# Self-attention of a fused decoder layer: key-value latents written three times side by side, one product with stacked weight halves in place of three

## The chip, the cores and the metric

One core of one Trainium2 chip runs the whole kernel in a single launch. The metric is the device time in microseconds (us). The engines are named as in the profile: PE is TensorE's matrix multiply and PEld its weight load, DVE is VectorE, ACT is ScalarE, POOL is GpSimd, SP is SyncE, which issues the DMAs here.

## The reference

Sixteen batch rows of 256 tokens with 256 features pass through three blocks with residuals: a self-attention with latents and three branches, a cross-attention over 77 context tokens, and a feed-forward with quantised activations. The change touches the self-attention alone. Cut to that:

```python
nq  = _rms(x @ w_cq, g_qnorm)                    # 96 query latents
q_nope, q_rope = nq @ w_dq_nope, _rope(nq @ w_dq_rope)
gate = softmax((x @ w_gate).mean(axis=1))
ckv = _rms(x @ w_ckv, g_kvnorm)                  # 32 key-value latents
k_nope = ckv @ w_dk_nope                         # 16 heads x 32
v1     = ckv @ w_dv                              # 16 heads x 32
k_rope = _rope(x @ w_krope / N_HEAD)
idx = sort(top_k(x @ w_imp, 64))                 # 64 selected tokens
ks, vs = sel @ w_selk, sel @ w_selv              # branch "selected"
kw, vw = x @ w_wink, x @ w_winv                  # branch "window"
a1 = attn(q, [k_nope, k_rope], v1, causal)       # branch "base"
out = (g0 * a1 + g1 * attn(q, ks, vs) + g2 * attn(q, kw, vw, causal)) @ w_proj
```

## The kernel before

The kernel runs self-attention for all 16 rows, then cross-attention, then the feed-forward. Every engine has its own program; semaphores tie them together, and each engine works strictly in the order in which its program is written.

In self-attention a period c stands for one batch row, and is cut into 16 slots h, one for each head (`period` in every engine's block, L679 for PE). In slot h PE makes the task of the slot, then the scores of head h (`scores`, L629), then the steps of the slot (`PE_STEPS`, L286), and in odd slots the value products of two earlier heads (`values`, L654). The steps of slots 1 to 15 prepare the next row while this one's heads run: "xnT" (the normed row, transposed) in slot 2, "lat" in 3, "srow" in 4, "proj" of the row before and "nT" in 6, "krope" and "rank" in 7, "gate" in 8, "selT" in 9, "value2" in 11, "value0" in 12, "value1" in 13, "value3" in 14 and "value4" in 15. A task (g, n) makes a part of the queries and keys of head group g; slots 0 to 7 make groups 2 and 3 of this row, slots 8 to 15 groups 0 and 1 of the next one. The product of the key-value latents with the key weights is in n = 1, so in slots 1, 5, 9 and 13 (L572); that with the value weights is in value2 and value3 (L551); the products with the query weights are in n = 2 and 3 (L578, L580).

Products of float32 numbers that must be precise are made of 16-bit halves: a number is kept as an upper half and a lower one, and `product` (L470) adds three matmuls, upper x upper, upper x lower, lower x upper. Weights are split once at the start: ACT writes the upper halves (L707), DVE the lower ones (L915), as soon as all loads have landed (`SETUP`, L223); all engines begin once a few early loads are there (`EARLY`, L222). The loads are issued by SP, one after another (L399 to L411).

The latents of a row go this way: ACT normalises them in slot 4 (`normed_latents`, L794, four copies into nlat), PE transposes them in slot 6 (`latent_transposes`, L507, two transposes of 128 columns: 96 query latents and 32 key-value latents together), ACT writes the upper halves with the gain (L763), DVE the lower halves (L1002). The weights w_q, w_kn and w_v1 have 128 rows, with zeros in the rows of the other kind of latents.

What follows on the engines in slots 6 and 7: on DVE the counts of `chosen_columns` (L962), the rope products of task (3, 3) (L984 to L986), the maxima of head 7 (`maxima`, L1061 to L1066) and the rope products of krope (L984); on ACT the exponentials of head 6 (`exps`, L809) and their upper halves (`uppers`, L817). DVE's order in a slot is: the normalisation of a pair of heads in even slots (L1075 to L1083), the task, the maxima, the steps. ACT's order is: exponentials and upper halves of the head before, then the tasks' copies and the steps; in slot 1 it also writes xn for the next row (`norm`, L713). PE's scores of head h wait until ACT has the exponentials of head h - 2 (L635).

Of the kernel before, what the change touches and what calls it, by code (L numbers as in the profile page):

```python
# [16 lines left out]
ALU = mybir.AluOpType  # L17
# [7 lines left out]
P = 128  # L25
# [83 lines left out]
def self_attention(nc, io, x1_dram, ident, hmax):  # L109
# [4 lines left out]
    with ExitStack() as ctx:  # L114
# [9 lines left out]
                eng.sem_inc(s.sem, s.first)  # L124


        w_lat = sb("w_lat", [P, CT, LC])
        w_imp = sb("w_imp", [P, CT, P])

# [8 lines left out]
        w_winv = halved("w_winv", [P, CT, HEADS * VD])  # L138
        w_selv = halved("w_selv", [P, CT, HEADS * VD])
        w_q = halved("w_q", [P, GROUPS * PARTS * P])  # L140
        w_kn = halved("w_kn", [P, GROUPS * P])
        w_v1 = halved("w_v1", [P, HEADS * VD])
        w_kr = halved("w_kr", [P, CT, 2 * P])
        w_proj = sb("w_proj", [P, GROUPS, C])
        g_lat = sb("g_lat", [P, 1])
        rope_k = sb("rope_k", [P, 2, T])
        rope_q = sb("rope_q", [P, 2, T])
        maskb = sb("maskb", [P, 2 * P], BF16)
# [17 lines left out]
        lat = sb("lat", [P, TT, LC])  # L166
        ms = sb("ms", [P, TT, 2])
        rlat = sb("rlat", [P, TT, 2])
        nlat = sb("nlat", [P, TT, P])
        nT2 = both_rows("nT", [P, T])  # L170
        scol = sb("scol", [P, TT])
        cnt = sb("cnt", [P, TT])
        chosen = sb("chosen", [P, TT])
# [41 lines left out]
        for tile, name, room in ((w_kr, "w_kr", "PT"), (w_win, "w_win", "PH"), (w_kn, "w_kn", "st1"),  # L215
                                 (w_q, "w_q", "st1"), (w_sel, "w_sel", "PT"), (w_v1, "w_v1", "Pr"),
                                 (w_winv, "w_winv", "Pr"), (w_selv, "w_selv", "PT")):
            flat_ = [t[:, :] if len(t.shape) == 2 else t[:, :, :].rearrange("p a b -> p (a b)") for t in tile]
            size, at = flat_[0].shape[1], taken.get(room, 0)
            to_halve.append((name, flat_, rooms[room][:, at:at + size]))  # L220
            taken[room] = at + size
        EARLY = 16 * len(early) + 2  # L222
        SETUP = 16 * (len(loads) + len(to_halve)) + 14  # L223
        WEIGHTS_NEEDED = {"krope": 1, (0, 0): 2, (0, 1): 3, (0, 2): 4, (0, 3): 5, "value2": 6, "value0": 7, "value4": 8}
        HALVED_IN = {6: (0, 2), 8: (2, 4), 9: (4, 5), 10: (5, 7), 11: (7, 8)}

# [165 lines left out]
        @block.sync  # L392
        def _(sp):
            prime(sp, *s_group)
            def load(r, tile, sig):
                sp.dma_start(tile[:, :, :], io["x"][bass.ds(r, 1)].rearrange(
                    "o (i p) c -> p (o i) c", p=P)).then_inc(sig.sem, 16)

            load(0, xin, s_x)  # L399
            for tile, name in early:  # L400
                dst = tile[:, :] if len(tile.shape) == 2 else tile[:, :, :]
                sp.dma_start(dst, io[name]).then_inc(s_early.sem, 16)
            for name, _, room in to_halve:
                src = io[name]
                sp.dma_start(room, src if len(src.shape) == 2 else src.rearrange("p a b -> p (a b)"))\
                    .then_inc(s_w.sem, 16)
            for tile, name in loads:
                src = io[name]
                dims = len(tile.shape)
                dst = tile[:, :] if dims == 2 else tile[:, :, :] if dims == 3 else tile[:, :, :, :]  # L410
                sp.dma_start(dst, src).then_inc(s_w.sem, 16)  # L411

            def transpose(r, h):

                s_pl.wait_ge(sp, r, h + 1)
                s_pv.wait_ge(sp, r, h + 1 - RING)
                n = nth_head(r, h) % RING
                sp.dma_start_transpose(PT[:, n, :, :], halves_of(r, h).rearrange("p a b -> p (a b)"))\
                    .then_inc(s_pt[n // 2].sem, 16)

            def group(r, g):

                s_s.wait_ge(sp, r, GROUP * (g - 1), 1 if g < 2 else 0)
                s_rot.wait_ge(sp, r, 1 + 3 * (g + 1))
                s_copy.wait_ge(sp, r, 3 * (g + 1))
                for j in range(GROUP):
                    for part in range(PARTS):
                        sp.dma_start(QK[PART * part:PART * (part + 1), g % 2, j, :],  # L430
                                     st[PART * j:PART * (j + 1), g % 2, part, :])\
                            .then_inc(s_group[g % 2].sem, 16)

            def period(c, par, prev, cur, nxt):
                for h in range(HEADS):
                    if h == 0 and cur:
                        group(c, 1)
                    if h == 4 and cur:
                        group(c, 2)
                    if h == 8 and cur:  # L440
                        group(c, 3)
                    if h == 12 and nxt:
                        group(c + 1, 0)
                    if h == 0 and prev:
                        transpose(c - 1, HEADS - 1)
                    if h and cur:
                        transpose(c, h - 1)
                    if h == 8:
                        if prev:
                            s_x1.wait_ge(sp, c - 1, 1)  # L450
                            sp.dma_start(x1_dram[bass.ds(c - 1, 1)].rearrange("o p c -> p (o c)"),
                                         xres[:, :, :].rearrange("p a b -> p (a b)")).then_inc(s_out.sem, 16)
                        if c + 2 < B:

                            s_xn.wait_ge(sp, c + 1, 2)
                            load(c + 2, xin, s_x)
                    if h == 12 and cur:

                        s_out.wait_ge(sp, c, 0)
                        load(c, xres, s_xres)  # L460

            periods(sp, period)
            s_out.wait_all(sp, B)

        @block.tensor
        def _(pe):
# [40 lines left out]
            def latent_transposes(r, par):  # L507
                bank = step_bank(r, "nT")
                s_nlat.wait_ge(pe, r, 4)
                for i in range(TT):  # L510
                    m = pe.transpose(bank[:, i * P:(i + 1) * P], nlat[:, i, :], ident[:, :])
                m.then_inc(s_nT_ps.sem, 1)

            def shared_key(r, par):
# [25 lines left out]
            def head_values(r, par, k):  # L540
# [3 lines left out]
                if k < 2:  # L544
                    s_low.wait_ge(pe, r, 1)
                    for c in range(CT):
                        m = product(bank, cut(xnT2[par], ALL, c, tile), cut(w_winv, ALL, c, ALL), start=(c == 0),
                                    stop=(c == CT - 1))
                elif k < 4:
                    s_low.wait_ge(pe, r, 2)  # L550
                    m = product(bank, cut(nT2[par], ALL, tile), cut(w_v1, ALL, ALL))  # L551
                else:
                    s_low.wait_ge(pe, r, 3)
                    for c in range(CT):
                        m = product(bank, cut(selT2[par], ALL, c, ALL), cut(w_selv, ALL, c, ALL),
                                    start=(c == 0), stop=(c == CT - 1))
                m.then_inc(s_v_ps.sem, 1)

            def task(r, par, g, n):
# [9 lines left out]
                                        cut(xnT2[par], ALL, c, ALL), start=(c == 0), stop=(c == CT - 1))  # L569
                elif n == 1:  # L570
                    s_low.wait_ge(pe, r, 2)
                    product(halves[:, 0, :], cut(w_kn, ALL, slice(g * P, (g + 1) * P)), cut(nT2[par], ALL, ALL))  # L572
                    for c in range(CT):
                        m = product(halves[:, 1, :], cut(w_win, ALL, c, col(0)), cut(xnT2[par], ALL, c, ALL),
                                    start=(c == 0), stop=(c == CT - 1))
                elif n == 2:
                    for part in (1, 2):
                        m = product(halves[:, part - 1, :], cut(w_q, ALL, col(part)), cut(nT2[par], ALL, ALL))  # L578
                else:
                    product(halves[:, 0, :], cut(w_q, ALL, col(0)), cut(nT2[par], ALL, ALL))  # L580
                    s_low.wait_ge(pe, r, 3)
                    for part in range(PARTS):
                        for c in range(CT):
# [115 lines left out]
        def _(act):  # L699
# [48 lines left out]
            def take(r, par, step):  # L748
# [11 lines left out]
                    copy(lat[:, :, :], in_halves(bank)[:, :, 0:LC], s_lat)  # L760
                elif step == "nT":
                    s_nT_ps.wait_ge(act, r, 1)
                    copy(nT2[par][0][:, :], bank[:, 0:T], s_nT, scale=g_lat[:, 0:1])  # L763
                elif step == "gate":
                    s_gate.wait_ge(act, r, 1)
                    act.activation(gexp[:, :], bank[:, 0:3], ACT.Exp, bias=gmax[:, 0:1],
# [27 lines left out]
            def normed_latents(r):  # L794
                s_root.wait_ge(act, r, 2)
                for i in range(TT):
                    for n, (a, z) in enumerate(((0, QL), (QL, QL + KVL))):
                        copy(nlat[:, i, a:z], lat[:, i, a:z], s_nlat, scale=rlat[:, i, n:n + 1])

            def exps(r, h):  # L800
                S = head_scores(h)
# [99 lines left out]
        def _(dve):  # L901
# [8 lines left out]
            def lower_weights(first, end):  # L910
                if first == 0:
                    dve.wait_ge(s_w.sem, SETUP)
                for n, (_, tile, room) in list(enumerate(to_halve))[first:end]:
                    dve.wait_ge(s_upper.sem, n + 1)
                    dve.scalar_tensor_tensor(tile[1], room, WSCALE, tile[0], ALU.mult, ALU.subtract)\  # L915
                        .then_inc(s_lower.sem, 1)

# [71 lines left out]
            def take(r, par, step):  # L989
# [9 lines left out]
                    importance_ranks(r)  # L999
                elif step == "nT":  # L1000
                    s_nT.wait_ge(dve, r, 1)
                    dve.scalar_tensor_tensor(nT2[par][1][:, :], bank[:, 0:T], g_lat[:, 0:1], nT2[par][0][:, :],  # L1002
                                             ALU.mult, ALU.subtract).then_inc(s_low.sem, 1)
                elif step == "rank":
                    pick_columns(r)
# [1120 lines left out]
```

## Time and profile before

| | us |
|---|---|
| median of 3 runs | 2022.94 (2016.79 to 2023.33) |
| profiled execution, its own time | 2019.72 |
| its span | 2017.9 |
| granted TensorE clock over the span | 0.92 |
| PE busy in the span | 1665.1 (83%) |
| PEld busy | 1318.9 (65%) |
| DVE busy | 1427.3 (71%) |
| ACT busy | 1298.5 (64%) |
| POOL busy | 939.6 (47%) |

The page also cuts the span into 40 slices; self-attention fills the first 23 or so, and there PE is busy nine tenths or more in nearly every slice. A share of busy time is a mean over a stretch, and a matmul's end is modelled, so that starts of matmuls tell more than their durations. In the timelines a row of several instructions in a run ("x6") has the time from the first start to the last end.

### The profile page before, as it was taken

The numbers are of one execution on the slowest core, as the hardware profiler recorded it, in microseconds if no ns is written. First come the engines' busy times: TensorE is split into PE (matmuls) and PEld (weight loads), VectorE is DVE, ScalarE is ACT, GpSimd is POOL, SyncE is SP. The second block draws the span as 40 slices with busy tenths as digits, with TensorE's granted clock in tenths as the row PEclk, the third lists the DMA queues.
The fourth block names the chain that finished last, engine by engine and source line by source line (L and its number), as shares of the span: only waits on it lengthen the run. The fifth ranks groups of instructions, "written<-read, shape, count | busy, mean of one in ns | idle before, by whom it ended". The sixth has DMA issues, their size and how long they took to land. (4 is left out here: it accounts for less than half of the span.)

```text
span 2017.9 us, 48085 instructions
## 1 busy us (share of the span) xinstructions
PE 1665.1 (83%) x17408; PEld 1318.9 (65%) x17408; DVE 1427.3 (71%) x3332; ACT 1298.5 (64%) x3150; POOL 939.6 (47%) x688
## 2 busy tenths in 40 slices
PE   3899999999999999999999985577877767980039
PEld 2678777877877877877887764355555546870038
DVE  4777877787777787777787753766666654659876
ACT  3677787787787787778778762354455544569443
POOL 0466566665665665666666552344333320004530
PEclk7999999999999999999999986799999988995569
DMA  4598998899999889889989995011111132430343
GB/s 164 124 193 177 177 189 187 177 190 190 180 180 193 182 182 187 179 185 188 184 176 193 184 187 144 1 39 36 45 34 34 34 68 91 144 131 10 125 135 125
DMA packets 553277, 279.79 MB, mean 139 GB/s; under 512 B 496896, under 2 KB 509952, under 8 KB 552704
## 3 DMA queue, kind: packets, MB, share of 16 engines
q1 hardware_dynamic: 553088, 277.27, 61.0%
q8 instruction: 118, 1.93, 0.4%
q14 instruction: 71, 0.58, 0.1%
HBM read 46.23 MB, written 29.36 MB: 37 GB/s over the span
## 5 line engine op out<-in xcount | busy, mean ns | idle before, releaser
L876 POOL TENSOR_TENSOR PH<-Pr,PH 128x896 f16<-128x896 f32 x256 | 483.3, 1888 | 117.0 <-ACT PH L711 117.0
L809 ACT ACTIVATE Pr<-ps,nmax 128x256 f32<-128x256 f32 (+2 forms) x1536 | 451.8, 403 | 117.2 <-DVE nmax L1066 116.8
L641 PE MATMUL ps<-QK 96*128 96x128 f32 (+2 forms) x2048 | 500.8, 373 | 3.5 <-ACT Pr L809 2.3
L856 POOL TENSOR_TENSOR st<-rot 128x512 f32<-128x512 f32 (+1 forms) x208 | 211.6, 1018 | 371.9 <-DVE rot L986 371.9
L641 PEld LDWEIGHTS ps<-QK 96*128 96x128 f32 x2048 | 292.4, 193 | 84.3 <-issue 72.0
L711 ACT ACTIVATE PH<-Pr 128x896 f16<-128x896 f32 x256 | 243.3, 950 | 26.2 <-DMA PT<-PH 11.1
L1061 DVE TENSOR_REDUCE nmax<-ps 128x2 f32<-128x512 f32 x256 | 175.2, 684 | 66.0 <-PE ps L641 65.8
L641 PE MATMUL ps<-maskb,identb 128*128 128x128 bf16 x1024 | 185.0, 221 | 0.0
L672 PE MATMUL ps<-V_upper,PT 128*128 128x33 f16 x2048 | 168.8, 178 | 13.7 <-DMA PT<-PH 13.7
L672 PEld LDWEIGHTS ps<-V_upper,PT 128*128 128x128 f16 x2048 | 162.4, 97 | 21.3 <-issue 16.5
L1833 PE MATMUL ps<-wdT_upper,oq_upper 128*128 128x256 f16 x192 | 53.4, 278 | 142.0 <-DVE oq_lower L2027 142.0
L675 PE MATMUL ps<-V_upper,PT 128*128 128x33 f16 x2048 | 168.5, 178 | 0.0
L673 PE MATMUL ps<-V_lower,PT 128*128 128x32 f16 x2048 | 168.5, 177 | 0.0
L673 PEld LDWEIGHTS ps<-V_lower,PT 128*128 128x128 f16 x2048 | 158.3, 96 | 5.4
L675 PEld LDWEIGHTS ps<-V_upper,PT 128*128 128x128 f16 x2048 | 158.0, 96 | 0.0
L641 PEld LDWEIGHTS ps<-maskb,identb 128*128 128x128 bf16 x1024 | 101.2, 99 | 65.3 <-issue 48.9
L1866 ACT ACTIVATE q<-G,inv 128x768 int16 (+1 forms) x96 | 88.7, 933 | 81.4 <-DVE oq_lower L2027 28.5
L1394 ACT ACTIVATE PT<-ps_x 77x512 f32<-77x512 f32 x128 | 69.3, 588 | 99.8 <-PE ps_x L1360 99.8
L1346 PE MATMUL ps_x<-Kbd,q 128*128 128x308 f32 x256 | 99.6, 546 | 39.4 <-DVE P L1543 25.8
L1030 DVE SCALAR_TENSOR_TENSOR V_lower<-ps,gate,V_upper 128x512 f16<-128x512 f32 (+1 forms) x96 | 71.7, 747 | 82.8 <-ACT V_upper L787 82.6
L1483 POOL TENSOR_TENSOR P<-P,ri 128x1232 f32<-128x1232 f32 x32 | 71.9, 2248 | 95.0 <-DVE ri L1551 95.0
L1833 PEld LDWEIGHTS ps<-wdT_upper,oq_upper 128*128 128x128 f16 x192 | 19.2, 100 | 144.7 <-DVE oq_lower L2027 142.2
(248 smaller groups left out, 4611.3 us busy)
## 6 DMA issues: line engine op xcount, KB each, us to landing
QK<-st SPq DMA_DIRECT2D x768, 104.0 KB, 2.2
u_scratch<-ubuf SPq DMA_DIRECT2D x16, 768.0 KB, 3.5
ubuf<-u_scratch SPq DMA_DIRECT2D x16, 768.0 KB, 4.2
xin<-in_x SPq DMA_DIRECT2D x16, 256.0 KB, 3.4
PT<-PH SPq DMA_TRANSPOSE x256, 3.9
x_residual<-in_x SPq DMA_DIRECT2D x16, 256.0 KB, 3.4
x_scratch<-x_residual SPq DMA_DIRECT2D x16, 256.0 KB, 3.0
x<-x_scratch SPq DMA_DIRECT2D x16, 256.0 KB, 2.6
```

Source lines behind the costliest of these rows:

```text
L641: return pe.matmul(out, left, right, start=start, stop=stop, skip_group_check=True)
L672: pe.matmul(to, up, VU[par][:, tile, h, :], start=first, stop=False, skip_group_check=True)
L673: pe.matmul(to[:, 0:VD], up, VL[par][:, tile, h, :], start=False, stop=False, skip_group_check=True)
L675: m = pe.matmul(to, low, VU[par][:, tile, h, :], start=False, stop=n == len(pieces) - 1, skip_group_check=True)
L711: act.activation(out, src, ACT.Copy, scale=scale).then_inc(sig.sem, 1)
L809: m = act.activation(Pr[:, h % 2, to:to + width], S[:, 64 + at:64 + at + width], ACT.Exp, bias=nmax[:, h % 2, c:c + 1])
L856: pool.tensor_tensor(out, rot1[:, k % 2, :, 0:width], rot2[:, k % 2, :, 0:width], ALU.add)\
L876: pool.tensor_tensor(both[:, 1, :], Pr[:, h % 2, :], both[:, 0, :], ALU.subtract)\
L1061: dve.tensor_reduce(m[:, 0:2], both(S1, T, T + KEEP), AX.X, ALU.max, negate=True)\
L1346: m = pe.matmul(bank(r, 2 * f + n)[:, 0:4 * CTX], q2[r][:, f, i * P:(i + 1) * P], Kbd[r][:, f, 4 * n:4 * n + 4, :].rearrange("p a b -> p ( ...
L1833: pe.matmul(out, left[0], right[0], start=start, stop=False)
L1866: act.activation(out, src, ACT.Copy, scale=inv[:, stage:stage + 1]).then_inc(sig.sem, 1)
```

## The change

The key-value latents are kept apart from the query latents and stacked three times. `normed_latents` writes the 32 key-value latents three times side by side, so nlat has 96 + 96 columns. `latent_transposes` makes four transposes into 96 rows each, where there were two into 128. ACT writes the upper halves of the 96 stacked rows (kvT) in one activation more, ahead of that for the query latents; DVE replaces the third 32 rows by the lower halves in one operation more. The key and value weights are loaded three times under one another, their second 32 rows are replaced by the lower halves; so the rows are upper, lower, upper against upper, upper, lower of the latents, and one matmul of 96 rows gives the sum of the three. The query products take 96 rows in place of 128. Three small loads of the stacked gain come ahead of the weights, and w_kn and w_v1 are loaded by three DMAs of 32 rows each.

```diff
-        w_kn = halved("w_kn", [P, GROUPS * P])
-        w_v1 = halved("w_v1", [P, HEADS * VD])
+        w_kn = sb("w_kn_stacked", [KV3, GROUPS * P], FP16)
+        w_v1 = sb("w_v1_stacked", [KV3, HEADS * VD], FP16)
+        g_kv = sb("g_kv", [KV3, 1])
-        nlat = sb("nlat", [P, TT, P])
-        nT2 = both_rows("nT", [P, T])
+        nlat = sb("nlat", [P, TT, QL + KV3])
+        nT2 = both_rows("nT", [QL, T])
+        kvT = [sb("kvT_%d" % r, [KV3, T], FP16) for r in range(2)]
...
-        EARLY = 16 * len(early) + 2
-        SETUP = 16 * (len(loads) + len(to_halve)) + 14
+        EARLY = 16 * (len(early) + 3) + 2
+        SETUP = 16 * (len(loads) + len(to_halve) + 4) + 14
...
+            for n in range(3):
+                sp.dma_start(g_kv[n * KVL:(n + 1) * KVL, :], io["g_lat"][QL:P, :]).then_inc(s_early.sem, 16)
             for name, _, room in to_halve:
                 src = io[name]
+                if name in ("w_kn", "w_v1"):
+                    for n in range(3):
+                        sp.dma_start(room[n * KVL:(n + 1) * KVL, :], src[QL:P, :]).then_inc(s_w.sem, 16)
+                    continue
...
             def latent_transposes(r, par):
                 bank = step_bank(r, "nT")
                 s_nlat.wait_ge(pe, r, 4)
-                for i in range(TT):
-                    m = pe.transpose(bank[:, i * P:(i + 1) * P], nlat[:, i, :], ident[:, :])
+                for at, part in ((0, slice(0, QL)), (T, slice(QL, QL + KV3))):
+                    for i in range(TT):
+                        m = pe.transpose(bank[0:QL, at + i * P:at + (i + 1) * P], nlat[:, i, part], ident[:, :])
                 m.then_inc(s_nT_ps.sem, 1)
...
-                    m = product(bank, cut(nT2[par], ALL, tile), cut(w_v1, ALL, ALL))
+                    m = pe.matmul(bank, kvT[par][:, tile], w_v1[:, :], start=True, stop=True)
...
-                    product(halves[:, 0, :], cut(w_kn, ALL, slice(g * P, (g + 1) * P)), cut(nT2[par], ALL, ALL))
+                    pe.matmul(halves[:, 0, :], w_kn[:, g * P:(g + 1) * P], kvT[par][:, :], start=True, stop=True)
...
-                        m = product(halves[:, part - 1, :], cut(w_q, ALL, col(part)), cut(nT2[par], ALL, ALL))
+                        m = product(halves[:, part - 1, :], cut(w_q, slice(0, QL), col(part)), cut(nT2[par], ALL, ALL))
...
                 elif step == "nT":
                     s_nT_ps.wait_ge(act, r, 1)
-                    copy(nT2[par][0][:, :], bank[:, 0:T], s_nT, scale=g_lat[:, 0:1])
+                    act.activation(kvT[par][:, :], bank[0:KV3, T:2 * T], ACT.Copy, scale=g_kv[:, 0:1])
+                    copy(nT2[par][0][:, :], bank[0:QL, 0:T], s_nT, scale=g_lat[0:QL, 0:1])
...
                 for i in range(TT):
-                    for n, (a, z) in enumerate(((0, QL), (QL, QL + KVL))):
-                        copy(nlat[:, i, a:z], lat[:, i, a:z], s_nlat, scale=rlat[:, i, n:n + 1])
+                    copy(nlat[:, i, 0:QL], lat[:, i, 0:QL], s_nlat, scale=rlat[:, i, 0:1])
+                    copy(nlat[:, i, QL:QL + KV3].rearrange("p (n d) -> p n d", n=3),
+                         lat[:, i, QL:QL + KVL].unsqueeze(1).to_broadcast([P, 3, KVL]), s_nlat, scale=rlat[:, i, 1:2])
...
+                    if name in ("w_kn", "w_v1"):
+                        tile, room = [t[SECOND] for t in tile], room[SECOND]
                     dve.scalar_tensor_tensor(tile[1], room, WSCALE, tile[0], ALU.mult, ALU.subtract)\
                         .then_inc(s_lower.sem, 1)
...
                 elif step == "nT":
                     s_nT.wait_ge(dve, r, 1)
-                    dve.scalar_tensor_tensor(nT2[par][1][:, :], bank[:, 0:T], g_lat[:, 0:1], nT2[par][0][:, :],
+                    dve.scalar_tensor_tensor(kvT[par][THIRD, :], bank[THIRD, T:2 * T], g_kv[THIRD, 0:1],
+                                             kvT[par][THIRD, :], ALU.mult, ALU.subtract)
+                    dve.scalar_tensor_tensor(nT2[par][1][:, :], bank[0:QL, 0:T], g_lat[0:QL, 0:1], nT2[par][0][:, :],
                                              ALU.mult, ALU.subtract).then_inc(s_low.sem, 1)
```

Here KV3 is 96, KVL 32, QL 96, and SECOND and THIRD are rows 32 to 63 and 64 to 95.

## Rows read from the trace of the kernel before

**Rows 1.** Busy time by stretches (us): time, PE, PEld, DVE, ACT, POOL, clock, DMA.
```profile
600.00:700.00 100.00, 98.42 (x1208) 80.02 (x1208) 76.17 (x208) 74.21 (x205) 60.86 (x43) 1.00 0.91 187
```
**Rows 2.** Waits of PE, 100 to 1100 us: waited for, total, times, longest.
```profile
PE ps L481 <- ACT xn L711: 18.6, 14, 1.4
```
**Rows 3.** Timeline of ACT: start, duration, instruction, [idle before <- releaser].
```profile
542.69 0.26 ACT L766 ACTIVATE gexp<-ps,gmax 128x3 f32<-128x3 f32 x1 [4.19 <-DVE gmax L1016]
...
551.13 1.76 ACT L809 ACTIVATE Pr<-ps,nmax 128x256 f32<-128x256 f32 x6 [1.67 <-DVE nmax L1066]
...
578.42 1.76 ACT L809 ACTIVATE Pr<-ps,nmax 128x256 f32<-128x256 f32 x6 [2.68 <-DVE nmax L1066]
...
582.72 0.91 ACT L711 ACTIVATE xn<-xn,rstd 128x256 f32<-128x256 f32 x2
```
**Rows 4.** Timeline of DVE in the same row.
```profile
535.44 0.28 DVE L1066 TENSOR_REDUCE nmax<-ps 128x2 f32<-128x128 f32 x1
535.81 0.69 DVE L984 SCALAR_TENSOR_TENSOR rot<-ps,rope_k 128x512 f32<-128x512 f32 x1
...
546.86 0.49 DVE L1010 SCALAR_TENSOR_TENSOR selT_lower<-ps,selT_upper 128x128 f16<-128x128 f32 x2 [1.60 <-ACT selT_upper L711]
...
573.00 1.51 DVE L1030 SCALAR_TENSOR_TENSOR V_lower<-ps,gate,V_upper 64x512 f16<-64x512 f32 x2 [2.05 <-ACT V_upper L787]
```
**Rows 5.** Timeline of DVE in slots 6 and 7.
```profile
532.21 0.48 DVE L1002 SCALAR_TENSOR_TENSOR nT_lower<-ps,g_lat,nT_upper 128x256 f16<-128x256 f32 x1
...
534.50 0.69 DVE L1061 TENSOR_REDUCE nmax<-ps 128x2 f32<-128x512 f32 x1 [0.49 <-PE ps L641]
```
**Rows 6.** Timeline of ACT in slots 4 to 7.
```profile
522.16 1.76 ACT L809 ACTIVATE Pr<-ps,nmax 128x256 f32<-128x256 f32 x6 [0.90 <-DVE nmax L1066]
...
531.70 0.47 ACT L711 ACTIVATE nT_upper<-ps,g_lat 128x256 f16<-128x256 f32 x1 [3.28 <-PE ps L511]
532.07 1.75 ACT L809 ACTIVATE Pr<-ps,nmax 128x256 f32<-128x256 f32 x6
534.34 0.95 ACT L711 ACTIVATE PH<-Pr 128x896 f16<-128x896 f32 x1 [0.52 <-DMA PT<-PH]
```
**Rows 7.** Timeline of PE; weights are 128*128 or 96*128, then the moving operand.
```profile
531.28 0.38 PE L511 MATMUL ps<-ident,nlat 128*128 128x128 f32 x2
...
554.84 0.92 PE L641 MATMUL ps<-QK 96*128 96x448 f32 x2
555.60 0.22 PE L641 MATMUL ps<-maskb,identb 128*128 128x128 bf16 x1
...
558.00 0.27 PE L472 MATMUL ps<-nT_upper,w_kn_upper 128*128 128x256 f16 x1
558.11 0.27 PE L473 MATMUL ps<-nT_lower,w_kn_upper 128*128 128x256 f16 x1
```
**Rows 8.** Latent transposes: duration min/median/max in ns, first and last start.
```profile
L511 PE MATMUL ps<-ident,nlat x32: 272/273/306, 19.7 to 1111.9; 128*128 128x128 f32 x32
```
**Rows 9.** Groups of DVE, 100 to 1100 us: busy us, mean ns of one.
```profile
L1030 DVE SCALAR_TENSOR_TENSOR V_lower<-ps,gate,V_upper 64x512 f16<-64x512 f32 x28 | 21.0, 749 | 27.3 <-ACT V_upper L787 27.1
...
L1010 DVE SCALAR_TENSOR_TENSOR selT_lower<-ps,selT_upper 128x128 f16<-128x128 f32 x28 | 6.8, 286 | 22.0 <-ACT selT_upper L711 22.0
```
**Rows 10.** DMA issues of SP at the start, in order of time.
```profile
3.30 0.43 SPq L402 DMA_DIRECT2D g_lat<-in_g_lat  x1
3.78 0.43 SPq L405 DMA_DIRECT2D PT<-in_w_kr  x1
```
**Rows 11.** Timeline of ACT at the start.
```profile
26.46 0.63 ACT L707 ACTIVATE w_kr_upper<-PT 128x512 f16<-128x512 f32 x1 [5.79 <-DMA w_proj<-in_w_proj]
```
**Rows 12.** Busy time by stretches: around one wait for xn, and in cross-attention.
```profile
509.30:512.70 3.40, 2.00 (x29) 1.69 (x28) 3.17 (x8) 3.37 (x11) 2.23 (x2) 1.00 1.23 155
...
1479.43:1482.84 3.41, 1.37 (x8) 0.70 (x6) 2.05 (x4) 2.20 (x5) 3.41 (x3) 1.00 0.02 6
1482.84:1486.25 3.41, 3.16 (x6) 2.19 (x7) 0.48 (x1) 0.10 (x1) 0.46 (x1) 0.50 0.55 174
```

More of the change, by code:

```diff
@@ L124, in prime @@
                 eng.sem_inc(s.sem, s.first)
+        KV3 = 3 * KVL
+        SECOND, THIRD = slice(KVL, 2 * KVL), slice(2 * KVL, KV3)
         w_lat = sb("w_lat", [P, CT, LC])
@@ L217, in self_attention @@
                                  (w_winv, "w_winv", "Pr"), (w_selv, "w_selv", "PT")):
+            if name in ("w_kn", "w_v1"):
+                size, at = tile.shape[1], taken.get(room, 0)
+                to_halve.append((name, [tile[:, :], tile[:, :]], rooms[room][0:KV3, at:at + size]))
+                taken[room] = at + size
+                continue
             flat_ = [t[:, :] if len(t.shape) == 2 else t[:, :, :].rearrange("p a b -> p (a b)") for t in tile]
@@ L402, in _ @@
                 sp.dma_start(dst, io[name]).then_inc(s_early.sem, 16)
+            for n in range(3):
+                sp.dma_start(g_kv[n * KVL:(n + 1) * KVL, :], io["g_lat"][QL:P, :]).then_inc(s_early.sem, 16)
             for name, _, room in to_halve:
                 src = io[name]
+                if name in ("w_kn", "w_v1"):
+                    for n in range(3):
+                        sp.dma_start(room[n * KVL:(n + 1) * KVL, :], src[QL:P, :]).then_inc(s_w.sem, 16)
+                    continue
                 sp.dma_start(room, src if len(src.shape) == 2 else src.rearrange("p a b -> p (a b)"))\
@@ L577, in task @@
                     for part in (1, 2):
-                        m = product(halves[:, part - 1, :], cut(w_q, ALL, col(part)), cut(nT2[par], ALL, ALL))
+                        m = product(halves[:, part - 1, :], cut(w_q, slice(0, QL), col(part)), cut(nT2[par], ALL, ALL))
                 else:
-                    product(halves[:, 0, :], cut(w_q, ALL, col(0)), cut(nT2[par], ALL, ALL))
+                    product(halves[:, 0, :], cut(w_q, slice(0, QL), col(0)), cut(nT2[par], ALL, ALL))
                     s_low.wait_ge(pe, r, 3)
@@ L912, in lower_weights @@
                     dve.wait_ge(s_w.sem, SETUP)
-                for n, (_, tile, room) in list(enumerate(to_halve))[first:end]:
+                for n, (name, tile, room) in list(enumerate(to_halve))[first:end]:
                     dve.wait_ge(s_upper.sem, n + 1)
+                    if name in ("w_kn", "w_v1"):
+                        tile, room = [t[SECOND] for t in tile], room[SECOND]
                     dve.scalar_tensor_tensor(tile[1], room, WSCALE, tile[0], ALU.mult, ALU.subtract)\
```

## The prediction

> **What bounds the kernel now.** I read the view by stretches first. In the self-attention stage TensorE (PE) is busy 98% of the time, VectorE (DVE) 76%, ScalarE (ACT) 74% [rows 1]. That looks like a PE bound, and it is the reading to distrust, because ends of matmuls are modelled there. The Trainium skill's page "Perfetto Trace Analysis" (section "Identifying the Most-Contended Engine") says that the busy share of matmuls does not tell how near PE is to its limit, and points to the weight loads instead; here these are at 80% [rows 1]. By the busy share the change would save all of PE's time; by that rule nothing follows yet.
>
> So next I read who waits for whom. In 1000 us PE waits 18.6 us, 14 times, once per batch row, always at the transposes of the next row's xn (slot 2), always for ACT, 1.4 us at most [rows 2]. If PE stands still once in each row, the question is what ACT was doing before that, so I follow the wait backwards through the timelines of ACT and DVE. xn was made at 582.72 by an ACT that had been busy without a gap since it waited 2.68 us for DVE's maxima of head 0 [rows 3]. DVE had worked without a gap up to those maxima since it waited 2.05 us for ACT's value4 copies (573.00) [rows 4]. ACT had those after an unbroken run behind the maxima of head 14, and so on: such handovers alternate five times, at selT, value2, value1, value4 and xn, back to DVE's krope products at 535.81. The first is shown too: DVE's maximum for the gate releases ACT at 542.69, ACT's selT_upper releases DVE at 546.86, and the maxima of head 10 release ACT at 551.13 [rows 3, 4]. Between 535.81 and 583.6 no link waits for PE. The same handovers stand in the rows before and after this one.
>
> A row therefore has two parts. From krope (slot 7) to xn and exp(1) of slot 2 (some 48 us) the ACT/DVE chain sets the time, and PE, though nearly always busy, arrives early and waits. From there to krope PE sets the time: DVE waits for PE at slot 7 [rows 5], ACT waits 3.28 us for the latent transposes [rows 6]. Rows follow one another every 72.8 us, by the first and last latent transposes, 15 rows apart [rows 8]; PE's part is the remaining 24 or so.
>
> **The change part by part.**
> *PE, removed.* In the timeline of PE one 256-column product follows the next by 0.11 us (558.00 to 558.11) [rows 7]; of 512 columns it is twice that. A row loses 2 of 3 matmuls in each of four w_kn products and two w_v1 products: 8 x 0.108 + 4 x 0.216 = 1.73 us. No row shows 16-bit weights of 96 rows. The nearest are the scores, 96 rows in float32: 2 x 448 columns take 0.76 us (554.84 to 555.60), 0.85 ns a column, and the 128-row transposes 0.11 for 128 columns (below), the same [rows 7]. So I take 96 rows to cost what 128 do; the bounds are 0 and a weight load that is not hidden, at most another 0.11 each.
> *PE, added.* Two more transposes per row. A pair of them takes 0.38 us where one takes 0.27, so the second starts 0.11 after the first [rows 7, 8]: +0.22, net -1.51 us per row.
> *Where it lies.* The w_kn products are in slots 1, 5, 9 and 13, the w_v1 products in 11 and 14. Only slot 5 (0.22) lies in PE's part; 1.51 us lie in the chain's part and turn into a longer wait of PE, before the scores of head 2 and at xn. In PE's part the 0.22 of slot 5 and the 0.22 of the transposes in slot 6 cancel: the latent transposes end when they did.
> *ACT in slot 6.* One more activation (kvT), priced like nT_upper, 0.47 us [rows 6], of which 0.37 count, because the next one starts that much later. It is put ahead of nT_upper. Queued behind it are exp(6) and the upper halves of head 6, which now wait 0.52 us for a DMA [rows 6]: covered. Without that cover it would be 0.37 per row.
> *DVE in slot 6.* It waits for both activations (+0.37) and has one more operation of 256 elements, 0.48 us like nT_lower, 0.40 of it before the next start [rows 5]. Together +0.77. The new one works on partitions 64 to 95 and nT_lower behind it starts at 0. Two V_lower on different halves of the partitions take 1.51 us, twice the mean of 0.749, while two selT_lower on the same partitions overlap by 0.08 (0.49 for 2 x 0.286) [rows 4, 9]; so I add 0.10: +0.87. The Trainium skill's page "VectorE: DVE Perf Modes" (section "Two Vector instructions with no wait between them") says why: an instruction that starts in another group of 32 partitions than the one before starts only when all before it have finished. The trace agrees with it, by those 1.51 us; without it the sum would be 1.5 us less over 15 rows.
> *Who waits for DVE.* Behind nT_lower stand the counts, the products of the last task, the maxima of head 7 and krope. The maxima wait 0.49 us for PE, and could start 0.08 before the end of what precedes them; krope starts at 535.81, where the last of the maxima ends at 535.72 and could be overlapped by 0.08 [rows 4, 5]. Cover: 0.49 + 0.08 + 0.09 + 0.08 = 0.74. So krope, the head of the chain, comes 0.87 - 0.74 = 0.13 us later, and the row with it. The two gaps are the same within 10 ns in 14 of the 16 rows. 15 rows x 0.13 = +2.0 us; bounds 0 (if the overlap holds) and 15 x 0.87 = 13.1 (no cover).
> *ACT in slot 4.* Two copies write 96 elements where they wrote 32. nT_upper writes 256 in 0.47 us, so they cost less than that more each, and 0.90 us of waiting follows [rows 6]: nothing, or up to 0.9 without that wait.
> *Start.* SP issues a DMA every 0.47 us [rows 10]. Three loads of g_kv go ahead of all weights: +1.4 us. The two pairs of extra issues for w_kn and w_v1 come while earlier, larger loads are still moving, and 128 KB less is moved; I count them at nothing. The first weights are halved when the last load has landed, after ACT waited 5.79 us [rows 11], so the +1.4 counts; bounds 0 (the DMA queues catch up) and 7 x 0.47 = 3.3. The later start of the layernorm and row 0's longer latent step lie under that wait.
> *End.* In the last row nothing follows the chain; the 0.22 of slot 5 is a gain there: -0.2.
> Sum: +2.0 + 1.4 - 0.2 = +3.2. The profiled execution took 2019.7 us (span 2017.9 and 1.8 around it), so 2022.9. The median of the three runs, 2022.9 too, is 3.2 above the profiled one, and the runs spread by 6.5, which is as much as the 0.3% (6 us) that a measurement can tell from no change.
>
> **The rivals.**
> *PE is the bound after all.* For it: 98% busy [rows 1]. Against it: the wait in each row [rows 2] and a chain with no link to PE. It would give 15 x 1.51 = 22.7 us less the start's 1.4: 2019.7 - 21.3 = 1998.
> *The clock falls (slower).* PE's freed time is idle in one place. Before xn it now stands still up to 1.4 us; with the change 1.0 to 1.3 us before the scores of head 2 and 1.5 to 1.8 after them. In cross-attention a stretch in which PE was busy 1.37 of 3.41 us was followed by one at half clock (1.2 of 2.4 GHz), while the stretch around the wait in self-attention has 2.00 busy of 3.40 and stays at full clock [rows 12]. A fall would come just as PE's part begins, and 3.41 us at half clock cost 1.7. [...] In every row: 2022.9 + 15 x 1.7 = 2048; in a third of them 2031. Against it: the scores of head 2 stand between the two waits.
> *The cover of slot 6 fails (slower).* DVE's longer step lands whole on krope: 2019.7 + 13.1 + 1.4 - 0.2 = 2034. For it: the cover, 0.74, is smaller than the step. Against it: its regularity.
> *The change does not do what it says:* 96-row products that stream more slowly would lie in the same hidden place but for the nine w_q products of slots 6 and 7, at most 9 x 0.11 x 15 = 15 us and then as the rival before. That is counted with it.
>
> **How the numbers follow.** Chain as it stands: 0.68 (2022.9, own range 2016 to 2029). Clock: 0.12. PE bound: 0.11. Cover fails: 0.09. The range 2012 to 2038 takes in the first, the last and the clock in up to nine rows (0.05): 0.82. Faster by over 0.3%: 0.11 and 0.03 of the first case; slower: 0.09, 0.10 of the clock's and 0.04 of the first; the same: 0.63.
>
> **What would show it.** PE's wait for xn and exp(0) grows from about 20 us in 1000 to some 35 to 42; PE's busy share falls by about 2 points; ACT still starts behind DVE's maxima at heads 10, 12, 14 and 0; the distance from krope to xn stays; DVE's wait of 0.49 before the maxima of head 7 is gone and krope no longer waits for PE; the last load lands about 1 us later. I am wrong if the rows get shorter by about 1.5 us, if a granted clock below 1.00 appears inside the rows, or if krope comes much more than 0.13 us later after the latent transposes.

## The result and the profile after

The changed kernel takes 2066.57 us (median of 5 runs, 2060.76 to 2069.11) where the kernel before takes 2022.94 in the same session. The ratio is 1.0217, 95% interval 1.0197 to 1.0238: 44 us slower, far outside the range that was predicted. The profiled execution took 2063.01 us, with a span of 2061.1.

Busy time by stretches of the changed kernel, the columns as in [rows 1]:
```profile
600.00:700.00 100.00, 91.45 (x1130) 73.07 (x1127) 77.12 (x217) 78.65 (x216) 61.87 (x44) 1.00 0.92 176
100.00:1100.00 1000.00, 934.45 (x11317) 743.55 (x11318) 751.87 (x2038) 751.88 (x2052) 592.68 (x411) 0.99 0.94 178
```
TensorE (PE) lost 7 points of its busy share in the stretch of [rows 1], where some 2 had been expected from the shorter products; over the 1000 us it lost 4.3, from 97.7% to 93.4%. In these 1000 us the trace has 11317 matmuls, where the kernel before has 11900; the removed products explain little of that, since the changed kernel with its time restored (below) has 11773. Less work is done per time: the rows themselves got longer. What PE now waits for is in its waits from 100 to 1100 us (who waited, for whom: total, times, longest):
```profile
PE ps L688 <- DMA PT<-PH: 42.5, 35, 4.4
PE ps L496 <- ACT xn L727: 13.5, 12, 1.4
PE ps L487 <- ACT st L727: 5.8, 13, 0.9
PE ps L657 <- ACT Pr L827: 4.0, 8, 0.5
```
The wait for xn, the only one of weight in [rows 2], even became smaller. New is the first line: the value products wait 35 times, 42.5 us in all, for the DMAs that transpose the halved probabilities from PH into PT. No line of these DMAs is in the diff. ScalarE (ACT) waits for the same transposes before it may write into PH again:
```profile
ACT PH L727 <- DMA PT<-PH: 38.5, 32, 5.8
```
In the kernel before that wait was 3.3 us:
```profile
ACT PH L711 <- DMA PT<-PH: 3.3, 5, 1.4
```
The transposes themselves come next, first in the kernel before, then in the changed one (SyncE's instruction that issues them, ns min/median/max, and the us from issue to landing):
```profile
L418 SPq DMA_TRANSPOSE PT<-PH x222: 1295/1590/3494, 98.6 to 1099.4; - x111
...
DMA to landing us min/median/max: 3.4/4.0/7.5
```
```profile
L433 SPq DMA_TRANSPOSE PT<-PH x214: 1295/2104/3810, 99.4 to 1099.8; - x107
...
DMA to landing us min/median/max: 3.9/4.7/6.8
```
Each transpose takes 0.7 us longer to land, and its issue 0.5 us longer, though it moves the same bytes by the same instruction. The queue they stand in (q1; packets, MB, share of the 16 engines, 200 to 1100 us) had little to spare; before, then after:
```profile
q1 hardware_dynamic: 400003, 164.27, 89.2%
```
```profile
q1 hardware_dynamic: 383000, 158.12, 93.2%
```
It moves 4% less in the same time and is busy for 4 points more. What the change did to these transfers is found where the tiles lie. It gives w_kn and w_v1 one stacked tile each in place of two (2048 bytes of each partition less), widens nlat (512 more) and adds kvT (1024) and g_kv (4, which take 32). That is 480 bytes less, and every tile allocated behind them moved by as much. PH went from byte 185600 of each partition to 185120, PT from 199936 to 199456: from multiples of 256 (185600 = 725 x 256) to 32 past one. A transposed block has 128 columns of 2 bytes, 256 bytes per partition, so each of its rows now lies across such a boundary.

### The profile page after: what moved, and what is told of

It reads as the page before. It is cut to its first block and busy times, and to the rows that moved or that the text cites. A ratio compares the mean times of both kernels' runs of the same rounds, so it can differ in the third digit from the quotient of the medians.

```text
span 2061.1 us, 47804 instructions
## 1 busy us (share of the span) xinstructions
PE 1652.3 (80%) x17248; PEld 1303.0 (63%) x17248; DVE 1434.4 (70%) x3348; ACT 1305.4 (63%) x3166; POOL 940.4 (46%) x688
## 5 line engine op out<-in xcount | busy, mean ns | idle before, releaser
L894 POOL TENSOR_TENSOR PH<-Pr,PH 128x896 f16<-128x896 f32 x256 | 483.5, 1889 | 146.2 <-ACT PH L727 145.9
```

The costliest lines, as they stand in the source:

```text
L894: pool.tensor_tensor(both[:, 1, :], Pr[:, h % 2, :], both[:, 0, :], ALU.subtract)\
```

## The experiments

Theory A: the place of the tiles slows the transposes, and these have become the bound. Rival B: the added instructions of ACT and VectorE (DVE) lengthen the rows, the mechanism that the prediction had priced at 0.13 us a row. Rival C: the fall of the clock.

**The changed kernel with its tiles moved back.**
```diff
+        sb("spacer", [P, 120])
         VU = [sb("V_upper_%d" % r, ...
```


> The changed kernel with one unused tile of 480 bytes per partition ahead of the value tiles, so that every tile from there on, PH and PT with them, starts at the address it had in the kernel before (PH 185600 and PT 199936, both multiples of 256; in the changed kernel both lie 224 short of a multiple, at 32 past the one below). No instruction differs. Theory A, the place of the tiles in memory slows the transposing DMAs and these are what the value products now wait for: about 2023, within 8 us of the kernel before, and the median time of a transpose from issue to landing back from 4.7 us to 3.9. Theory B, the added steps of ScalarE and VectorE lengthen the row: stays at 2066, within 6 us. If both hold, the time lies between, and the part above 2023 is theirs.

Measured: 2021.85 us against 2021.47 for the kernel before, ratio 1.0004 (0.9992 to 1.0016). The whole loss is gone. PE's waits, 100 to 1100 us, and the landing of the transposes:
```profile
PE ps L497 <- ACT xn L728: 19.7, 14, 1.4
PE ps L658 <- ACT Pr L828: 10.0, 14, 1.0
PE ps L689 <- DMA PT<-PH: 6.0, 10, 1.9
PE ps L488 <- ACT st L728: 5.2, 13, 0.4
```
```profile
DMA to landing us min/median/max: 3.4/4.0/6.7
```
**The kernel before with its tiles moved by 32 bytes.**
```diff
+        sb("spacer", [P, 8])
         VU = [sb("V_upper_%d" % r, ...
```


> The kernel before with one unused tile of 32 bytes ahead of the value tiles: PH and PT then start 32 bytes past a multiple of 256, as in the changed kernel, and nothing else differs. Theory A: slower, 2055 to 2075, with value products waiting for the transposes. Theory B: no change, 2020 to 2026.

Measured: 2065.73 us, ratio 1.0223 (1.0197 to 1.0249). Eight unused floats make the kernel before as slow as the changed one, and the same lines appear in its trace:
```profile
PE ps L673 <- DMA PT<-PH: 26.6, 25, 3.4
```
```profile
DMA to landing us min/median/max: 3.9/4.7/7.2
```
Theory A stands, in both directions, and rival B falls: the loss comes without its instructions and goes with them in place. Rival C falls too as the cause. In consecutive stretches of 5 us between 110 and 1100 us the changed kernel shows five places with a granted clock below 1.00 (around 365, 440, 515, 740 and 965 us), this one two (120 and 680), and both lose the same 2.2%.

One more rival lies near: PH is not only read by the transposes. ACT writes it and GpSimd subtracts in it, and its new place might slow these instead. It does not: ACT's write takes 950 ns and GpSimd's subtraction 1888 or 1889 in the kernel before, in the changed one and in the one moved by 32 bytes.

**Which tile, and which boundary.** Four more placements of the changed kernel, by unused bytes ahead of PH and between PH and PT: 480 and 0, 0 and 480, 32 and 448, 480 and 32. The first of them:
```diff
+        sb("spacer", [P, 120])
         PH = sb("PH", [P, HALVES_RING, 2, PCOLS], FP16)
```


> The changed kernel with the 480 unused bytes just ahead of PH: PH and PT start at their old addresses, while st, QK and Pr stay where the change put them. Theory A in its narrow form, only source and target of the transposes count: as with all tiles moved back, about 2023. If the copies from st to QK count too (their target starts at 32 past a multiple of 64 in the changed kernel): between 2030 and 2060. Theory B: 2066.

> The changed kernel with the 480 unused bytes between PH and PT: only PT, the target that the transposes write, starts at its old address, PH, their source, stays 32 bytes past a multiple of 256. If the cost lies in writing to PT: about 2023, as with both moved. If it lies in reading PH: stays at 2066. If in both: between, about 2045. Theory B: 2066.

> The changed kernel with PH alone moved by 32 bytes, to 185152, a multiple of 64 but 64 past a multiple of 256; PT at its old address 199936. Theory A with a unit of 64 bytes: as with PH moved back, 2018 to 2024. With a unit of 256 bytes, the length of a transposed block's row: each read still crosses a unit's edge, 2060 to 2072, as with PH left at 32.

> The changed kernel with PH at its old address 185600, a multiple of 256, and PT, the target, 32 bytes past a multiple of 256. If only the source's place counts: 2018 to 2024. If the target's place costs as well, hidden so far behind the source's: 2035 to 2070.

| PH past a multiple of 256 | PT past a multiple of 256 | us | ratio to before (95%) | landing, median us |
|---|---|---|---|---|
| 0 | 0 | 2019.70 | 0.9996 (0.9986 to 1.0006) | 4.0 |
| 32 | 0 | 2070.13 | 1.0253 (1.0225 to 1.0282) | 4.7 |
| 64 | 0 | 2069.24 | 1.0233 (1.0198 to 1.0268) | 4.7 |
| 0 | 32 | 2022.73 | 1.0007 (0.9991 to 1.0024) | 4.0 |

In the first line st, QK and Pr are left where the change put them, so the copies from st to QK, which also stand in q1, don't count. Only the source that a transpose reads does: with PH in place, PT may lie 32 bytes past. And 64 bytes past is as bad as 32, so the unit is not 64. Whether it is 128 or 256 these placements don't tell, as none puts PH 128 past. The Trainium skill's page "DMA: Bandwidth & Descriptors" (section "How a descriptor splits into AXI transactions") says that a transaction must start at an address that is a multiple of 256, and that a descriptor which starts elsewhere begins at the boundary below and pays for bytes that it doesn't use. The four placements agree with it on the read side. By its count of beats (32 bytes each) a row of 256 bytes, taken as one descriptor, costs 8 beats where it starts on the boundary, 9 at 32 past it and 10 at 64 past; as an estimate from that page, the second placement should have been milder than the third. The runs don't show such a step: the landing grows by the same 18% in both.

**What became of PE's saving.** With the tiles in place the change gives the shorter products and no time: just what the prediction had said of it, so its reason can be tried. If a chain of handovers between ACT and DVE sets the row, a shorter chain must give time, and more with the change than without. On ACT in slots 9, 11, 13 and 15 the step of the next row is taken ahead of the task's copies:
```diff
-                    for r, step in slot_steps(c, h, prev, cur, nxt):
+                    steps = list(slot_steps(c, h, prev, cur, nxt))
+                    if h in (9, 11, 13, 15):
+                        steps = steps[-1:] + steps[:-1]
+                    for r, step in steps:
                         take(r, r % 2, step)
```


> The changed kernel with the tiles moved back (480 unused bytes ahead of the value tiles, measured 2021.9), and on ScalarE in slots 9, 11, 13 and 15 the step of the next row (selT, value2, value1, value4) taken ahead of that slot's task copies and heads copy, which stood before it: 0.8, 0.37, 0.8 and 0.37 us earlier in the row around 610 to 645 us, 2.3 us a row together. Theory A, the alternation of ScalarE and VectorE through these handovers sets the row while TensorE waits some 3.0 us a row (41 us of waits in 13.7 rows): 2.3 us less in each of 15 rows, about 1987, between 1980 and 2000. Rival, TensorE or the queues set the row: no gain, 2016 to 2024.

> The kernel before with the same order of ScalarE's steps in slots 9, 11, 13 and 15 and nothing else. Theory A: the gain stops at what TensorE waits in a row of this kernel, some 1.5 us (20.3 us in 13.7 rows), since its products are still the long ones: about 2001, between 1995 and 2010, so 10 to 20 us above the changed kernel with this order, and this difference is the saving of the change that the order had hidden. Rival, TensorE's products are not what is then left: as fast as the changed kernel with this order, within 4 us.

Together with the first run these make a square:

| | ACT's order as it was | steps of the next row first |
|---|---|---|
| long products (before) | 2020 to 2021 | 2020.13, ratio 0.9992 (0.9981 to 1.0003) |
| short products (change, tiles moved back) | 2021.85, ratio 1.0004 (0.9992 to 1.0016) | 2013.21, ratio 0.9965 (0.9951 to 0.9979) |

Either one alone gives nothing, both together give 0.35%. The sign is the expected one, the size is not: 8 us where 35 had been expected, and none instead of 20 without the change. The handovers that the edit meant did get shorter. DVE's wait for the value tiles in the changed kernel went from the first to the second of these lines:
```profile
DVE V_lower L1053 <- ACT V_upper L805: 86.3, 42, 2.6
```
```profile
DVE V_lower L1056 <- ACT V_upper L805: 42.6, 42, 2.8
```
The chain as a whole hardly did, so its weight was tried less than was meant. From krope to the scaling of xn (medians over twelve rows, as in the table further down) it went from 46.68 to 45.97 us with the change and from 46.64 to 46.95 without it, where 2.3 us less had been meant. ACT now reaches its value copies before PE has made the products, and waits there. With the change, this wait went from the first to the second line, and without it from 10.7 to 40.7 us:
```profile
ACT V_upper L805 <- PE ps L490: 4.6, 14, 0.9
```
```profile
ACT V_upper L805 <- PE ps L490: 27.7, 35, 1.4
```
DVE's wait for PE before its maxima grew as well, from 22.8 to 43.0 us with the change and from 47.1 to 61.2 without it. With the change, PE's wait for ACT's copies to st, which the new order delays, grew from 5.2 to 8.7 us, and its wait for xn stayed (19.7 and 18.5).

I first blamed another line of that trace. With the new order the instruction that writes the gate takes 1.70 us in place of 0.23, and ends with a subtraction of GpSimd (POOL) that had started 0.2 us ahead of it:
```profile
622.70 1.70 DVE L1076 TENSOR_SCALAR gate<-gexp,ginv 128x3 f32<-128x3 f32 x1
```
```profile
622.49 1.89 POOL L898 TENSOR_TENSOR PH<-Pr,PH 128x896 f16<-128x896 f32 x1
```
The gate was moved ahead of DVE's selT, and in a second run vareps, held in the same way, became a reduction, for which POOL sets a constant beside the variance (left out here); the third is the kernel before with ACT's steps first and both of these:
```diff
+                    if nxt and h == 9:
+                        gate_shares(c + 1)
...
-                    if nxt and h == 10:
-                        gate_shares(c + 1)
```
```diff
...
-                dve.tensor_scalar(vareps[:, :], meanvar[:, :, 1], LN_EPS, None, ALU.add).then_inc(s_ln.sem, 1)
+                dve.tensor_reduce(vareps[:, :], meanvar[:, :, 1:3], AX.X, ALU.add).then_inc(s_ln.sem, 1)
```


> The run with the steps first (2013.2), with VectorE's two small gate instructions moved from the end of slot 10 to slot 9, ahead of the lower half of selT, where VectorE waits for ScalarE anyway. In the run with the steps first, the instruction that writes gate takes 1.70 us a row instead of 0.23: it starts just after a subtraction of GpSimd (PH<-Pr,PH, 1.9 us) and ends with it. Theory A (the alternating chain sets the row, and this hold gave back what the new order had won): 1.5 us less in each of 15 rows, about 1991, between 1985 and 2002. Rival, TensorE or the queues keep the rows at this pace and the hold is slack: 2010 to 2016.

> The same, and vareps, which takes 1.12 us a row in slot 0 for two elements and also ends with GpSimd's subtraction, is computed by a reduction over the variance and a stored constant, a form that in this trace runs beside GpSimd's work at its usual length. Theory A: up to 0.9 us a row less, about 1978 where the run with the gate moved comes to 1991; TensorE's waits, 2.5 us a row with the steps first, would then be nearly used up, so between 1975 and 1992. Rival: no gain over the run with the gate moved, within 3 us.

> The kernel before with all three edits of the run with gate and vareps (steps first, gate early, vareps by a reduction). TensorE's waits in the kernel before with the steps first are 1.5 us a row, so at most 23 us below 2020: Theory A gives 1997 to 2006, some 15 to 22 us above the changed kernel with the same edits, and this difference is the saving of the stacked product that the chain had hidden. Rival, the saving is not there: within 4 us of the changed kernel with the same edits.

Measured: 2012.06 (0.9965, 0.9952 to 0.9977), 2013.12 (0.9961, 0.9944 to 0.9978) and 2019.18 (0.9992, 0.9978 to 1.0006). The first two came out as the rival had it, no gain: 1.5 and then 0.9 us a row less on DVE gave nothing, so these holds lay in slack. The third missed both of its cases. The gap between the last two, some 6 us, is about that in the square (7). The waits of PE in the changed kernel with both edits:
```profile
PE ps L497 <- ACT xn L728: 18.6, 14, 1.4
PE ps L488 <- ACT st L728: 8.7, 13, 0.7
PE ps L689 <- DMA PT<-PH: 4.6, 7, 2.1
```
The wait for xn is what stands out: 18.6 us before [rows 2], 19.7 with the tiles moved back, 18.6 here. It answers little to what happens upstream in the row; the most is in the kernel before with ACT's steps first, where it is 15.1. What is left to try is its own slot: in the trace with the tiles moved back ACT goes from exp(0) to the upper half, the copies and xn without a gap. So the last run, which keeps the gate and vareps edits, takes xn ahead of the upper half and of the heads copy in slot 1.
```diff
+                    if h == 1 and nxt and cur:
+                        exps(c, 0)
+                        take(steps[0][0], steps[0][0] % 2, steps[0][1])
+                        norm(c + 1, 1 - par)
+                        uppers(c, 0)
...
+                    if h == 9 and len(steps) == 3:
+                        steps = [steps[0], steps[2], steps[1]]
```


> The changed kernel with its tiles moved back and the three edits of the run with gate and vareps, except that in slot 9 selT is taken behind the task's copies (ahead of the heads copy only), and that on ScalarE in slot 1 the four xn instructions and the task's copies come ahead of the upper half of head 0 and of the heads copy. The traces show what is left of TensorE's idle time in that kernel: 2.50 us a row, of it 1.35 at the transposes of xn, the same in every kernel so far, and 0.81 at products that wait for ScalarE's copies to st to free a bank. If this local wait for xn, and no longer the chain of handovers, is what TensorE loses: xn comes up to 1.1 us earlier (0.85 for the upper half, 0.27 for the heads copy), and 0.27 of the bank wait goes, so up to 1.3 us less in each of 15 rows, about 1994, between 1990 and 2005. If the late upper half holds up the transposes of the first head pair, or TensorE's time only moves to the next wait: 2008 to 2020.

Measured: 2021.50 us, ratio 0.9998 (0.9981 to 1.0015), 1.5 us above the second of the expected cases. As that case had it, the wait for xn halved and others took its place:
```profile
PE ps L497 <- ACT xn L728: 8.5, 13, 0.7
PE ps L658 <- ACT Pr L828: 8.0, 13, 0.6
PE ps L488 <- ACT st L728: 5.1, 13, 0.4
PE ps L488 <- ACT OT L728: 5.1, 13, 0.4
```
In addition the clock fell: in the profiled execution five of fourteen rows are 2.8 us longer between xnT and the latent step than the others (20.8 to 20.9 for 18.0). One such place, by stretches:
```profile
583.40:586.80 3.40, 2.44 (x32) 1.83 (x31) 2.73 (x7) 3.40 (x9) 1.29 (x1) 1.00 0.62 142
586.80:590.20 3.40, 2.81 (x9) 1.80 (x10) 0.88 (x3) 3.37 (x10) 3.40 (x3) 0.63 1.08 239
590.20:593.60 3.40, 3.40 (x41) 3.16 (x40) 1.65 (x7) 2.67 (x9) 2.24 (x3) 0.50 0.87 183
```
PE had waited around xn, and shortly after the granted clock is at the lower of its two levels, 1.2 GHz, for nearly 7 us (587.7 to 594.5, by slices of half a us). Five times 2.8 us are 14 us of this profiled execution, whose span was 2027.2; taken off, an estimated 2013 would be left. By this estimate the earlier xn gains nothing even at the full clock, as the profiled execution with the gate and vareps edits had a span of 2008.2. The traced execution is the slowest of twelve (2009.29 to 2029.06), and no trace shows where the clock fell in the others.

## Why the prediction was wrong

Its time, 2022.9, is 44 us too low, and the range's upper end 29 too low. The step that failed is the list of parts itself: "The change part by part" has terms for PE, ACT, DVE, SyncE's issues, the start and the end, and none for the tiles that move. The duration of a transpose entered as a constant. In its place the runs show a transpose that takes 4.7 us in place of 4.0 when its source PH starts 32 bytes past a multiple of 256; this move alone takes the kernel before from 2021.47 to 2065.73 us. The wait for a transpose was even used as a cover: the 0.52 us for which head 6's upper half waited for PT<-PH [rows 6] hid ACT's new instruction. Of the signs the prediction had named, "the distance from krope to xn stays" failed, and a clock below 1.00 did appear inside the rows, the latter as a by-product. None of the rivals was the mechanism. The nearest in time, a fall of the clock in every row (2048), had the wrong cause.

The rest can be compared with the run whose tiles were moved back. That this run's 2021.85 lies near the forecast of 2022.9 confirms little of the sum: its +3.2 us are less than the 6 us that the prediction itself gave to the measurement. The table has medians over twelve rows of three distances that make up a row, from the timelines of ACT and DVE (latent copy to krope; krope to the scaling of xn; from there to the next latent copy), in us:

| | latent to krope | krope to xn | xn to latent | row |
|---|---|---|---|---|
| before | 4.11 | 46.64 | 21.57 | 72.46 |
| change, tiles moved back | 4.21 | 46.68 | 21.58 | 72.52 |
| change as it is | 4.21 | 48.32 | 22.64 | 75.35 |

- *DVE in slot 6, +0.87, less cover, +0.13 a row.* Measured +0.10. The line that the prediction built on is there. kvT's lower half takes 0.48 us and nT_lower starts 0.50 behind it, not overlapped; the maxima of head 7 no longer wait for PE, and krope stands right behind them:
```profile
533.32 0.48 DVE L1023 SCALAR_TENSOR_TENSOR kvT<-ps,g_kv,kvT 32x256 f16<-32x256 f32 x1 [0.61 <-ACT nT_upper L728]
533.82 0.48 DVE L1025 SCALAR_TENSOR_TENSOR nT_lower<-ps,g_lat,nT_upper 96x256 f16<-96x256 f32 x1
...
535.54 0.68 DVE L1084 TENSOR_REDUCE nmax<-ps 128x2 f32<-128x512 f32 x1
...
536.67 0.68 DVE L1005 SCALAR_TENSOR_TENSOR rot<-ps,rope_k 128x512 f32<-128x512 f32 x1
```
- *ACT in slot 6, covered.* Right with the tiles in place: the upper half of head 6 starts 2.56 us after the latent copy (532.45 to 535.01), where before it was 2.64 (531.70 to 534.34 in [rows 6]).
```profile
532.45 0.47 ACT L780 ACTIVATE kvT<-ps,g_kv 96x256 f16<-96x256 f32 x1 [2.94 <-PE ps L528]
...
535.01 0.95 ACT L728 ACTIVATE PH<-Pr 128x896 f16<-128x896 f32 x1
```
- *Start, +1.4.* Mis-sized: the first weights are halved at 26.89 instead of 26.46 [rows 11], +0.43. The lower bound, the queues catching up, was the nearer one.
```profile
26.89 0.63 ACT L724 ACTIVATE w_kr_upper<-PT 128x512 f16<-128x512 f32 x1 [4.88 <-DMA w_proj<-in_w_proj]
```
- *PE's saving of 1.51 us a row is hidden.* Right in size: with the tiles in place PE's waits over 1000 us grow from 20.3 us (18.6 for xn [rows 2], 1.1 for transposes, 0.6 for exp) to 40.9, by 1.5 us in each of 13.8 rows, and the time stays. Where it waits was less exact: xn and exp(0), for which the forecast had 35 to 42, make 29.7 of it, and the rest stands at transposes and at ACT's copies to st.
- *Why it is hidden.* Here the prediction claimed too much. It took the wait for xn as the end of a 48 us chain, and the row as that chain plus PE's part, with no link that waits for PE. The chain that it followed has none, but close beside it ACT does wait for PE, and this costs nothing only because ACT's next link waits 0.58 us for DVE anyway:
```profile
558.20 0.69 ACT L787 ACTIVATE V_upper<-ps,gate 128x512 f16<-128x512 f32 x1 [0.67 <-PE ps L474]
559.48 1.76 ACT L809 ACTIVATE Pr<-ps,nmax 128x256 f32<-128x256 f32 x6 [0.58 <-DVE nmax L1066]
```
With so little slack beside it, the chain has little to give while PE is left as it was. The square agrees: it reads as two limits of nearly the same length, though this is argued from the waits and not shown by a run of its own. With PH in place, the wait for xn follows ACT's order in slot 1 (18.6 to 8.5 us) more than what happens upstream (15.1 to 19.7). That any one of the two is "the bound" can't be said of this kernel. What caps the gain of both at 0.35% was not settled. The gate and vareps were not it, and the wait for xn only changed places with others when it was attacked. The queue of the transposes was not tried as the cap: it is 89.2% busy before and 91.2% with ACT's steps first and the change, where ACT's wait for it has grown from 4.9 us (tiles moved back) to 10.8.

The simplest kernel that beats both is the changed one with its tiles moved back and ACT's steps first: 2013.21 us, 0.35% below the kernel before (0.21 to 0.49%) and 2.6% below the change as it was made. The two with the gate and vareps edits (2012.06 and 2013.12) can't be told from it.

## What to carry to other kernels

An edit that changes the size of any tile moves all tiles behind it, so write down ahead of it at which address the source of every transposing DMA lies, and hold it on a multiple of 256, which was fast here, by an unused tile or by the order of allocation. Before an edit is blamed for a loss, put its tiles back with a spacer, and put the same shift into the kernel before: two runs told the cause here. And where a wait is found at the end of a chain, read the waits beside the chain and their slack first, and shorten the chain and the waiting engine each alone and then both, before either is called the bound.

## What the runs showed that I had not expected

- The transposing DMAs of this kernel, with source rows of 256 bytes, land in 4.0 us when these start on multiples of 256 and in 4.7 us 32 or 64 bytes past. In a queue that was 89% busy this cost 2.2 to 2.5% of the whole kernel. The target may lie 32 past without a cost that the runs can tell (2022.73 against 2020.09 for the kernel before, ratio 1.0007).
- A DVE instruction over 3 elements took 1.70 us, held until a POOL subtraction ended (622.70 + 1.70 = 624.40; 622.49 + 1.89 = 624.38). The Trainium skill's page "SBUF — State Buffer" (section "Who interferes with whom") describes it: tensor_scalar can enter a mode with two ports, one of which belongs to POOL as well, and who comes first holds it for the whole instruction. The trace agrees. The other tensor_scalar that was held, vareps with 1.12 us, takes 0.16 us as a tensor_reduce, also while POOL subtracts.
- Of the kernels whose transposes read from multiples of 256, those that leave xn in its place show a granted clock below 1.00 between 110 and 1100 us once (with PT moved) or never, the one that takes xn early in four places, with a fifth just behind them at 1104. The changed kernel shows five such places, the kernel before with its tiles moved two. What makes the clock fall in one row and not in the next was not tried.
